# A decoder layer on one core: cross-attention's probability x value product made one unit after its transposes, memory probabilities transposed into a score bank

## The chip, the cores and the metric

The kernel runs as one program on one core of one Trainium2 chip. Time is device microseconds of a whole execution. Its engines, as the profile names them: PE is TensorE (PEld its weight loads), DVE is VectorE, ACT is ScalarE, POOL is GpSimd, SP is SyncE, which issues the loads and stores.

## What is computed

One decoder layer on x of 2 x 512 tokens of width 128, in float32, with a layer norm after each of three parts: causal self-attention with relative positions (16 heads of 8), cross-attention, and a mixture of 8 experts with capacity 128. The change lies in cross-attention, whose keys are the 512 tokens and 32 memories:

```python
mu = jnp.mean(x, axis=-1, keepdims=True)
var = jnp.mean(jnp.square(x - mu), axis=-1, keepdims=True)
xn = (x - mu) * jax.lax.rsqrt(var + EPS) * ln_g + ln_b
q = _split_heads(xn @ Wq)
kv = xn @ Wkv
k = _split_heads(kv[..., :INNER])
v = _split_heads(kv[..., INNER:])
mem = _split_heads(memories @ Wm)
k = jnp.concatenate([k, mem], axis=2)
v = jnp.concatenate([v, mem], axis=2)
dots = jnp.einsum('bhid,bhjd->bhij', q, k) * scale
attn = jax.nn.softmax(dots, axis=-1)
out = jnp.einsum('bhij,bhjd->bhid', attn, v)
```

There are 16 heads of 64 and a batch of 2.

## The kernel before

Every engine has its own program, written out by hand in order; they meet at semaphores. Self-attention comes first, then cross-attention, then the experts.

Cross-attention works on pairs of heads (8 pairs a batch, head 0 on partitions 0 to 63 and head 1 on 64 to 127) and, for each pair, on four tiles of 128 queries. One pair and one tile is a unit: 64 units, `u` from 0 to 63, four of them (`it` 0 to 3) a group. `slot` is u where the code is written out, and None inside the hardware loops. Unit u's code on PE begins with the scores of unit u+1 (`scores_b`, L765 to 778), so that the softmax of u+1 runs beside the transposes and the product of u.

The PSUM banks are given out by hand: 0 to 3 hold the scores (two banks of 272 columns for each head), 4 and 5 the transposed token probabilities of head 0 and 1, 6 the product's result in columns 0 to 127 and the transposed memory probabilities in columns 128 to 255, 7 the projections.

What each engine does in unit u:
- PE (`unit`, L874 to 950): scores of u+1, once both exponentials of u are done; four transposes of head 0 once POOL has normalised it; four of head 1 once DVE has; the memory projection of the next pair (it 0, L744 and L745, bank 6); the transpose of the 2 x 32 memory columns (L587, 64 columns); a piece of the projections of a later pair (K in it 0, V in halves in it 1 and 2, Q in it 3; L735 to L737, L761); then waits for three copies (v_evb, v_evm, a_evb) and makes the product: L944 with the memories, eight of L947 with the tokens, all into one 128 x 128 result.
- DVE (`unit`, L1227 to 1271): maximum of head 0 of u+1 (L1142); copy of head 0's transposes (`probT_b[0]`, L1235); copy of the memory transpose (`probTm`, L1241); in it 0 the memory pieces (L1126 to L1133); maximum of head 1; two reciprocals (L1148); normalising head 1 (L1152); then K's or Q's low part (L1137, L1121), a weight split (L1259) and, in a few units, layer-norm steps (L1085 to L1095).
- ACT (`unit`, L527 to 544): copy of head 1's transposes (L439, as soon as they are there), both exponentials of u+1 (L484), copy of the product's result into `outT_b` (shown as prob_a, whose memory it is), copy of a projection.
- POOL: normalises head 0 of u+1 (L344).

An fp32 matmul shows in the trace as two records. In unit 32 (`slot == NU`) PE also makes the first batch's output projection (L908, 64 records), and the last four units make the second's in pieces (`wo_b`, L871). Layer norms 2 and 3 stand in units 0 to 2, layer norm 4 in units 32 and 34.

## Time and profile before

| | us |
|---|---|
| median of 3 runs | 649.95 |
| lowest, highest | 646.73, 650.46 |
| the profiled execution | 648.77 |
| its span in the trace | 646.3 |
| PE busy in the span | 560.4 |
| DVE, ACT, POOL busy | 406.0, 279.1, 211.5 |

The span begins with the first recorded instruction and ends with the last; 2.5 us of the profiled execution lie around it. Busy time is the union of an engine's instructions; a matmul's end is modelled, so PE's busy time contains the tails of its pipeline. Idle time is read in front of the instruction that waited, with the instruction that released it.

### The profile page before, as it was taken

How to read it: one execution, taken by the hardware profiler on the slowest of the kernel's cores; microseconds unless marked ns; L12 is line 12 of the kernel's file. 1: busy time of each engine (PE TensorE's matmuls, PEld its weight loads, DVE VectorE, ACT ScalarE, POOL GpSimd, SP SyncE). 2: the span in 40 equal slices, each digit the busy share in tenths (PEclk: the TensorE clock that was granted, in tenths of full speed). 3: DMA queues.
4: the chain of work that ended last, by engine and by line, in shares of the span. 5: the costliest groups of instructions: out<-in, count | busy, mean ns of one | idle time of the engine just before them, and what ended most of it. 6: DMA issues, size and time to landing. Idle time of an engine off the chain costs nothing.

```text
span 646.3 us, 13799 instructions
## 1 busy us (share of the span) xinstructions
PE 560.4 (87%) x5051; PEld 432.7 (67%) x5051; DVE 406.0 (63%) x1177; ACT 279.1 (43%) x776; POOL 211.5 (33%) x350
## 2 busy tenths in 40 slices
PE   5899998989998989877898998899788998889983
PEld 3676666767766666556776776778666777778641
DVE  4344554454565655568677777774777777776456
ACT  1323233333333344334555555554455555555242
POOL 4344455465455545413111212111211212111124
PEclk9778888898888899987999999999999999999997
DMA  4100000000000000000000000000000000000001
GB/s 132 40 2 2 1 1 1 2 1 2 1 2 1 1 1 18 1 1 17 9 11 17 16 16 18 13 7 17 18 1 18 17 16 16 2 2 2 1 0 33
DMA packets 15753, 7.69 MB, mean 12 GB/s; under 512 B 2305, under 2 KB 15698, under 8 KB 15698
## 3 DMA queue, kind: packets, MB, share of 16 engines
q1 hardware_dynamic: 14898, 6.68, 3.8%
q8 instruction: 35, 0.57, 0.4%
q10 hardware_dynamic: 800, 0.27, 0.2%
q14 instruction: 20, 0.16, 0.1%
HBM read 6.41 MB, written 0.53 MB: 11 GB/s over the span
## 4 chain that ended last, share of the span: by engine, by line
PE 64%; DVE 18%; ACT 9%; issue 6%; POOL 1%; DMA 1%; DVEq 0%; ACTq 0%; POOLq 0%; SPq 0%
PE bank L587 15%; PE bank L664 9%; PE bank L947 8%; PE bank L671 6%; PE bank L775 5%; PE bank L707 4%; DVE stat_b L1142 4%; PE bank L944 4%; PE bank L640 3%; DVE probT_b L1235 2%; ACT prob_a L468 2%; ACT prob_b L484 2%; DVE stat_a L1074 2%; ACT probT_b L439 1%; PE bank L976 1%
## 5 line engine op out<-in xcount | busy, mean ns | idle before, releaser
L344 POOL TENSOR_SCALAR prob_b<-prob_b,stat_b 128x544 f32<-128x544 f32 x64 | 45.9, 718 | 243.2 <-DVE stat_b L1148 243.2
L468 ACT ACTIVATE prob_a<-bank,stat_a 128x488 f32<-128x488 f32 (+42 forms) x128 | 60.3, 474 | 131.9 <-DVE stat_a L1074 131.9
L484 ACT ACTIVATE prob_b<-bank,stat_b 128x544 f32<-128x544 f32 x128 | 90.4, 711 | 34.5 <-DVE stat_b L1142 33.5
L363 POOL TENSOR_SCALAR prob_a<-prob_a,stat_a 128x488 f32<-128x488 f32 (+42 forms) x128 | 60.8, 481 | 130.6 <-DVE stat_a L1079 130.6
L1142 DVE TENSOR_REDUCE stat_b<-bank 128x1 f32<-128x544 f32 x128 | 91.5, 715 | 11.5 <-PE bank L775 11.0
L1074 DVE TENSOR_REDUCE stat_a<-bank 128x1 f32<-128x488 f32 (+42 forms) x128 | 50.8, 420 | 69.5 <-PE bank L674 69.2
L439 ACT ACTIVATE probT_b<-bank 128x512 f32<-128x512 f32 x64 | 38.2, 597 | 106.4 <-PE bank L587 106.4
L587 PE MATMUL bank<-ident,prob_b 128*128 128x128 f32 (+1 forms) x576 | 81.4, 283 | 0.0
L947 PE MATMUL bank<-probT_b,v_pair 128*64 128x128 f32 x1024 | 70.7, 281 | 0.0
L587 PEld LDWEIGHTS bank<-ident,prob_b 128*128 128x128 f32 (+1 forms) x576 | 61.7, 140 | 12.9 <-issue 5.9
L587 PE MATMUL bank<-ident,prob_a 128*128 128x128 f32 (+3 forms) x320 | 63.1, 332 | 1.2 <-POOL prob_a L363 1.2
L664 PE MATMUL bank<-kT_high,q_heads_high 128*128 128x488 f32 (+42 forms) x128 | 46.9, 366 | 18.5 <-ACT prob_a L468 13.4
L947 PEld LDWEIGHTS bank<-probT_b,v_pair 128*64 128x64 f32 x1024 | 55.1, 137 | 7.7
L944 PE MATMUL bank<-probTm,vm_pair 64*128 64x128 f32 x128 | 29.7, 312 | 34.0 <-DVE k_low L1133 14.6
L944 PEld LDWEIGHTS bank<-probTm,vm_pair 64*128 64x128 f32 x128 | 18.8, 184 | 51.6 <-DVE probT_b L1235 28.3
L1148 DVE RECIPROCAL stat_b<-stat_b 128x1 f32<-128x1 f32 x128 | 20.8, 162 | 51.2 <-ACT prob_b L484 50.7
L587 PEld LDWEIGHTS bank<-ident,prob_a 128*128 128x128 f32 (+3 forms) x320 | 41.1, 157 | 11.0 <-issue 9.2
L1215 DVE COPY probT_a<-bank 128x512 f32<-128x512 f32 (+3 forms) x40 | 27.4, 685 | 31.1 <-PE bank L587 30.7
L775 PE MATMUL bank<-k_high,q_high 64*128 64x272 f32 x256 | 44.5, 343 | 0.8
L1235 DVE COPY probT_b<-bank 128x512 f32<-128x512 f32 x64 | 43.5, 680 | 1.1 <-PE bank L587 1.1
L664 PEld LDWEIGHTS bank<-kT_high,q_heads_high 128*128 128x128 f32 x128 | 26.6, 208 | 23.5 <-DVE q_pos L1063 20.1
L664 PE MATMUL bank<-kT_low,q_heads_high 128*128 128x488 f32 (+42 forms) x128 | 41.6, 325 | 0.0
(178 smaller groups left out, 1148.3 us busy)
## 6 DMA issues: line engine op xcount, KB each, us to landing
w_pair<-in_L_xattn_Wkv SPq DMA_DIRECT2D x32, 64.0 KB, 1.9
w_pair<-in_L_xattn_Wq SPq DMA_DIRECT2D x16, 64.0 KB, 1.9
w_pair<-in_L_xattn_Wm SPq DMA_DIRECT2D x16, 64.0 KB, 1.9
xwo_sb<-in_L_xattn_Wo SPq DMA_DIRECT2D x1, 512.0 KB
we_sb<-in_L_ffn_W SPq DMA_DIRECT2D x1, 512.0 KB
out_x<-prob_a SPq DMA_DIRECT2D x2, 256.0 KB, 2.5
x_sb<-in_x SPq DMA_DIRECT2D x1, 256.0 KB, 3.6
x_sb<-in_x ACTq DMA_DIRECT2D x1, 256.0 KB, 4.0
```

What stands on the lines that cost most here:

```text
L344: pool.tensor_scalar(row, row, stat_b[:, 2, 0:1], 1.0, ALU.mult, ALU.mult).then_inc(g_nb, 1)
L363: pool.tensor_scalar(row, row, stat_a[:, 2, gg % 2, t:t + 1], 1.0, ALU.mult, ALU.mult).then_inc(g_na, 1)
L468: act.activation(prob_a[gg % 2][:, t, 0:n], bank[:, t, 0:n], ACT.Exp, bias=stat_a[:, 0, gg % 2, t:t + 1], scale=1.0, accum_out=stat_a[:, 1 ...
L484: act.activation(prob_b[i][:, h, :].rearrange("p (c n) -> p c n", c=2), bank[:, 2 * h:2 * h + 2, 0:KH], ACT.Exp, bias=stat_b[:, 0, h:h + 1 ...
L587: return pe.transpose(out, in_, ident[0:k, 0:k])
L664: pe.matmul(bank[:, t, 0:n], q_heads[q][k][:, rows], keys[b][:, 0:n], start=(m == 0), stop=False, skip_group_check=True)
L775: last = pe.matmul(bank[:, 2 * h + c, 0:KH], q[k][OWN[h], it * P:(it + 1) * P], keys[k][OWN[h], KEYS_FROM[h] + c * KH:KEYS_FROM[h] + (c + ...
L944: pe.matmul(bank[:, 6, 0:P], vm_pair[k][:], probTm[:], start=True, stop=False, skip_group_check=True)
L947: last = pe.matmul(bank[OWN[h], 6, 0:P], v_pair[k][:, c, OWN[h]], probT_b[h][:, c, :], start=False, stop=(c == T - 1), tile_position=(0, X ...
L1074: dve.tensor_reduce(stat_a[:, 0, gg % 2, t:t + 1], bank[:, t, 0:GI * ORDER[gg % G] + QI * (t + 1)], AX.X, ALU.max, negate=True).then_inc(v ...
L1142: dve.tensor_reduce(stat_b[:, 0, h:h + 1], bank[:, 2 * h:2 * h + 2, 0:KH], AX.XY, ALU.max, negate=True).then_inc(v_maxb, 1)
L1235: dve.tensor_copy(probT_b[0][:], bank[:, 4, :].rearrange("p (c n) -> p c n", n=P)).then_inc(v_evb, 1)
```

## The change

- The product of a unit is made in the next unit's code, after that unit's transposes and projection (`pv_b`), and the last one after the loop. Its result is copied out by ACT one unit later as well (`out_copy`).
- The transposed probabilities have two sets of buffers. They are slices of `probT_a`, which self-attention no longer needs (order and trace call them probT_a); `probTm` is doubled too.
- The memory columns are transposed first, right behind the scores, into columns 272 to 399 of bank 2, beside 272 columns of scores. For that PE waits for both halves of the normalisation. DVE takes the second maximum (which reads bank 2) after this transpose and then copies it; ACT's second exponential waits for that copy, and so do the next scores.
- The transposes of head 0 and 1 wait for the copy of the same bank one unit back.
- The memory projection moves to bank 7 and behind the product in it 0, K to it 1, V whole to it 2; Q stays in it 3. On ACT the exponentials stand first in a unit, then the projection's copy, then head 1's transposes, then the result of the unit before. On DVE the reciprocals stand on both sides of the copy of head 0's transposes, and the memory pieces at the end.
- The first batch's output projection, its residual and layer norm 4 come one unit later.

The diff, cut to its core:

```diff
@@ -90,6 +90,7 @@
+TM_BANK, TM_COLS = 2, slice(KH, KH + P)
...
@@ -182,8 +183,8 @@
         vm_pair = [sb(f"vm_pair{k}", [2 * M, P]) for k in range(2)]
         prob_b = [sb(f"prob_b{i}", [P, 2, KEYS]) for i in range(2)]
         stat_b = sb("stat_b", [P, 3, 2])
-        probT_b = [sb(f"probT_b{h}", [P, T, P]) for h in range(2)]
-        probTm = sb("probTm", [2 * M, P])
+        probT_b = [[probT_a[:, 2 * i + h, :].rearrange("p (c n) -> p c n", n=P) for h in range(2)] for i in range(2)]
+        probTm = [sb(f"probTm{i}", [2 * M, P]) for i in range(2)]
         outT_b = prob_all[:, 0:2, :].rearrange("p k (c n) -> p (k c) n", n=S)
 
         x2T = prob_all[:, 2, 0:TT * P]
@@ -524,23 +525,32 @@
                         copy(probT_a[0:rows_n, t, :], bank[0:rows_n, 5, :], a_eva)
 
 
+            def out_copy(u, p, it):
+
+                act.wait_ge(pe_pvb, u + 1)
+                copy(outT_b[:, bass.ds(p, 1), it * P:(it + 1) * P], bank[:, 6, 0:P].unsqueeze(1), a_ob)
+
             def unit(pg, k, it, slot=None):
 
                 u = pg * 4 + it
-                last = slot == NB * NU - 1
-                act.wait_ge(pe_trb, u * 2 + 2)
-                copy(probT_b[1][:], bank[:, 5, :].rearrange("p (c n) -> p c n", n=P), a_evb)
-                if not last:
+                if slot != NB * NU - 1:
                     exp_b(u + 1, 0, 1 - it % 2)
+                    act.wait_ge(v_evm, u + 1)
                     exp_b(u + 1, 1, 1 - it % 2)
                 if slot == 3:
                     xn_evac(1)
-                act.wait_ge(pe_pvb, u + 1)
-                p = slot // T % NP if slot is not None else pg - pg_row[0]
-                copy(outT_b[:, bass.ds(p, 1), it * P:(it + 1) * P], bank[:, 6, 0:P].unsqueeze(1), a_ob)
-                if it in (0, 2) and (slot is None or slot < NB * NU - T):
-                    piece(pg + 1, 1 - k, (K, None, V)[it])
-                if it == 3 and (slot is None or slot < NB * NU - 2 * T):
+                if it in (1, 2) and (slot is None or slot < NB * NU - T):
+                    piece(pg + 1, 1 - k, (None, K, V)[it])
+                if it == 3 and slot != 3 and (slot is None or slot < NB * NU - 2 * T):
+                    piece(pg + 2, k, Q)
+                act.wait_ge(pe_trb, u * 2 + 2)
+                copy(probT_b[it % 2][1], bank[:, 5, :].rearrange("p (c n) -> p c n", n=P), a_evb)
+                if slot != 0:
+                    if slot is None:
+                        out_copy(pg * 4 + it - 1, pg - pg_row[0] if it else pg - (pg_row[0] + 1), (it - 1) % T)
+                    else:
+                        out_copy(u - 1, (slot - 1) // T % NP, (it - 1) % T)
+                if slot == 3:
                     piece(pg + 2, k, Q)
 
...
 
                 if u is not None:
                     pe.wait_ge(a_expb, u * 2 + 2)
+                    if not isinstance(u, int) or u > 0:
+                        pe.wait_ge(v_evm, u)
                 if it == 0:
                     pe.wait_ge(v_pj, pg * V_PJ + V_PJ)
                 for c in range(2):
@@ -871,85 +884,102 @@
...
+            def transposes_mem(u, it):
+
+                pe.wait_ge(g_nb, u + 1)
+                pe.wait_ge(v_nb, u + 1)
...
+                transpose_to(bank[0:2 * M, TM_BANK, TM_COLS],
+                             prob_b[it % 2][:].rearrange("p h n -> p (h n)")[:, S:S + 2 * M]).then_inc(pe_trm, 1)
...
+            def transposes_b(it, h):
+
+                for c in range(T):
+                    last = transpose_to(bank[:, 4 + h, c * P:(c + 1) * P], prob_b[it % 2][:, h, TOKENS[h].start + c * P:TOKENS[h].start + (c + 1) * P])
+                last.then_inc(pe_trb, 1)
+            def pv_b(pg, k, it):
+
+                u = pg * 4 + it
+                pe.wait_ge(v_evb, u + 1)
+                pe.wait_ge(v_evm, u + 1)
+                pe.wait_ge(a_evb, u + 1)
+                if not isinstance(u, int) or u > 0:
+                    pe.wait_ge(a_ob, u)
+                if it == 0:
+                    pe.wait_ge(a_pj, pg * A_PJ + A_PJ)
+                pe.matmul(bank[:, 6, 0:P], vm_pair[k][:], probTm[it % 2][:], start=True, stop=False, skip_group_check=True)
+                for c in range(T):
+                    for h in range(2):
...
+                last.then_inc(pe_pvb, 1)
+
             def unit(pg, k, row, it, slot=None):
 
                 u = pg * 4 + it
+                projects = slot is None or slot < NB * NU - T
...
                 if it < T - 1:
                     scores_b(pg, k, it + 1, u)
                 elif slot != NB * NU - 1:
                     scores_b(pg + 1, 1 - k, 0, u)
+                transposes_mem(u, it)
...
                 for h in range(2):
...
-                    pe.wait_ge((g_nb, v_nb)[h], u + 1)
-                    if h == 1 and slot != 0:
-                        pe.wait_ge(a_ob, u)
...
-                    if h == 1 and it == 0 and (slot is None or slot < NB * NU - T):
-                        piece(pg + 1, 1 - k, (slot + T) // NU if slot is not None else row, MEM, 6)
...
+                    if slot != 0:
+                        pe.wait_ge((v_evb, a_evb)[h], u)
+                    transposes_b(it, h)
...
+                    pe.wait_ge(v_oa, 2 * NB * G)
+                    pe.wait_ge(a_pj, A_PJ + A_Q)
...
+                    wo_a(1)
...
-                if slot is None or slot < NB * NU - T:
-                    if it < T - 1:
-                        piece(pg + 1, 1 - k, ahead(1), (K, V, V)[it], tiles=range(2 * it - 2, 2 * it) if it else ())
...
+                if slot == NU + 1:
+                    pe.wait_ge(a_pj, (NP + 1) * A_PJ + A_Q)
...
+                if projects and it in (1, 2) and slot != NU + 1:
+                    piece(pg + 1, 1 - k, ahead(1), (None, K, V)[it])
+                if it == T - 1 and slot != 3 and (slot is None or slot < NB * NU - 2 * T):
+                    piece(pg + 2, k, ahead(2), Q)
...
-                pe.wait_ge(v_evb, u + 1)
-                pe.wait_ge(v_evm, u + 1)
-                pe.wait_ge(a_evb, u + 1)
...
-                pe.matmul(bank[:, 6, 0:P], vm_pair[k][:], probTm[:], start=True, stop=False, skip_group_check=True)
...
+                        wo_b(range(NP - 2), (0, ))
+                    else:
+                        if it == 1:
+                            pe.wait_ge(a_ob, u - 1)
+                            wo_b((NP - 2, ), (0, ))
+                        wo_b(range(NP - 1), (it, ))
+                if it:
+                    pv_b(pg, k, it - 1)
+                elif slot != 0:
+                    pv_b(pg - 1, 1 - k, T - 1)
+                if projects and it == 0:
+                    if slot == 0:
+                        pe.wait_ge(v_za, 2)
+                    piece(pg + 1, 1 - k, ahead(1), MEM)
                 if slot == 3:
                     pe.wait_ge(a_xn, 2)
-                    q_of_next()
+                    piece(pg + 2, k, ahead(2), Q)
+                if slot == NU + 1:
+                    pe.wait_ge(v_zb, 1)
+                    piece(pg + 1, 1 - k, ahead(1), K)
 
@@ -1231,25 +1262,26 @@
                 projects = slot is None or slot < NB * NU - T
                 if not last:
                     max_b(u + 1, 0)
+                dve.wait_ge(pe_trm, u + 1)
+                if not last:
+                    max_b(u + 1, 1)
+                dve.tensor_copy(probTm[it % 2][:], bank[0:2 * M, TM_BANK, TM_COLS]).then_inc(v_evm, 1)
+                if not last:
+                    recip_b(u + 1, 0, 1 - it % 2)
                 dve.wait_ge(pe_trb, u * 2 + 1)
-                dve.tensor_copy(probT_b[0][:], bank[:, 4, :].rearrange("p (c n) -> p c n", n=P)).then_inc(v_evb, 1)
+                dve.tensor_copy(probT_b[it % 2][0], bank[:, 4, :].rearrange("p (c n) -> p c n", n=P)).then_inc(v_evb, 1)
+                if not last:
+                    recip_b(u + 1, 1, 1 - it % 2)
                 if slot == 0:
                     residual_a(1)
-                if slot == NU:
+                if slot == NU + 1:
                     residual_b(0)
-                dve.wait_ge(pe_trb, u * 2 + 2)
-                dve.tensor_copy(probTm[:], bank[0:2 * M, 6, P:2 * P]).then_inc(v_evm, 1)
-                if projects and it == 0:
-                    piece(pg + 1, 1 - k, MEM, 6)
-                if not last:
-                    max_b(u + 1, 1)
-                if not last:
-                    recip_b(u + 1, 0, 1 - it % 2)
-                    recip_b(u + 1, 1, 1 - it % 2)
-                if projects and it == 0:
+                if projects and it == 1:
                     piece(pg + 1, 1 - k, K)
                 if it == T - 1 and (slot is None or slot < NB * NU - 2 * T):
                     piece(pg + 2, k, Q)
+                if projects and it == 0:
+                    piece(pg + 1, 1 - k, MEM)
                 if slot in SPLIT_XN:
                     b = SPLIT_XN.index(slot)
...
-                if slot == NU:
+                if slot == NU + 1:
                     ln_begin(4, row_tiles(z, 0))
-                if slot == NU + 2:
+                if slot == NU + 3:
                     ln_apply(4, row_tiles(z, 0), row_tiles(x2, 0))
 
             for b in range(NB):
```

PE, a unit with it 0 behind its scores, in the part of the program that is written out. Before:

```order
L587 MATMUL bank<-ident,prob_b 128x128 x8
L744 MATMUL bank<-ctxT,w_pair 128x32
L745 MATMUL bank<-w_pair,ctxT 32x128
L587 MATMUL bank<-ident,prob_b 64x128
L735 MATMUL bank<-xn_high,w_high 128x512
L736 MATMUL bank<-xn_low,w_high 128x512
L737 MATMUL bank<-xn_high,w_low 128x512
L944 MATMUL bank<-probTm,vm_pair 128x128
L947 MATMUL bank<-probT_b,v_pair 64x128 x8
```

After; the last two rows are the next unit's scores:

```order
L598 MATMUL bank<-ident,prob_b 64x128
L598 MATMUL bank<-ident,prob_b 128x128 x8
L911 MATMUL bank<-probTm,vm_pair 128x128
L914 MATMUL bank<-probT_a,v_pair 64x128 x8
L757 MATMUL bank<-ctxT,w_pair 128x32
L758 MATMUL bank<-w_pair,ctxT 32x128
L788 MATMUL bank<-k_high,q_high 128x272 x2
L788 MATMUL bank<-k_low,q_high 128x272 x2
```

The 64-column transpose is now first, the product (L911, L914) is that of the unit before, the memory projection stands behind it and the K projection is gone to the next unit.

DVE, the unit with it 0, from its first maximum on. Before:

```order
L1142 TENSOR_REDUCE stat_b<-bank 128x1
L1235 COPY probT_b<-bank 128x512
L1241 COPY probTm<-bank 64x128
L1126 CAST k_high<-bank 64x32 x2
L1128 COPY vm_pair<-bank 32x64 x2
L1133 TENSOR_TENSOR k_low<-bank,k_high 64x32 x2
L1142 TENSOR_REDUCE stat_b<-bank 128x1
L1148 RECIPROCAL stat_b<-stat_b 128x1 x2
L1152 TENSOR_SCALAR prob_b<-prob_b,stat_b 128x544
L1137 TENSOR_TENSOR k_low<-bank,k_high 128x512
```

After:

```order
L1173 TENSOR_REDUCE stat_b<-bank 128x1 x2
L1268 COPY probTm<-bank 64x128
L1179 RECIPROCAL stat_b<-stat_b 128x1
L1272 COPY probT_a<-bank 128x512
L1179 RECIPROCAL stat_b<-stat_b 128x1
L1183 TENSOR_SCALAR prob_b<-prob_b,stat_b 128x544
L1157 CAST k_high<-bank 64x32 x2
L1159 COPY vm_pair<-bank 32x64 x2
L1164 TENSOR_TENSOR k_low<-bank,k_high 64x32 x2
```

Both maxima now stand together, the memory copy directly behind them, the copy of the token transposes (L1272) between the reciprocals, and the memory pieces (L1157 to L1164) behind the normalisation.

## Rows read from the trace of the kernel before

**Rows 1.** Busy time by stretch: each engine's us (instructions), granted clock, DMA share, GB/s.

```profile
279.06:308.03 28.97, 23.56 (x189) 19.21 (x185) 21.45 (x66) 11.14 (x27) 6.97 (x8) 0.82 0.03 10
308.03:442.86 134.83, 121.02 (x1221) 97.44 (x1220) 100.81 (x259) 75.12 (x188) 26.28 (x36) 1.00 0.05 15
404.56:423.71 19.15, 17.33 (x177) 13.92 (x175) 14.48 (x38) 10.75 (x27) 3.61 (x6) 1.00 0.06 16
442.86:472.31 29.45, 24.80 (x241) 21.12 (x240) 17.69 (x52) 11.08 (x27) 4.77 (x7) 1.00 0.04 11
472.31:587.46 115.15, 102.89 (x1045) 83.03 (x1043) 86.47 (x222) 64.48 (x162) 20.74 (x30) 1.00 0.04 10
587.46:609.58 22.12, 21.74 (x213) 18.65 (x212) 10.34 (x26) 7.94 (x21) 2.40 (x4) 1.00 0.01 2
```

**Rows 2.** Grouped view, TensorE, 308.03 to 587.46: busy, mean ns, idle before.

```profile
L944 PE MATMUL bank<-probTm,vm_pair 64*128 64x128 f32 x112 | 25.9, 311 | 29.1 <-DVE k_low L1133 13.7 <-DVE probTm L1241 9.3 <-ACT probT_b L439 5.4
```

**Rows 3.** Timeline of TensorE in one group: start us, us, engine, line, operation.

```profile
406.44 0.31 PE L744 MATMUL bank<-ctxT,w_pair 128*128 128x32 f32 x2
...
407.01 0.30 PE L587 MATMUL bank<-ident,prob_b 128*64 128x128 f32 x1
...
409.04 0.46 PE L944 MATMUL bank<-probTm,vm_pair 64*128 64x128 f32 x2 [1.02 <-DVE k_low L1133]
...
410.54 0.39 PE L775 MATMUL bank<-k_high,q_high 64*128 64x272 f32 x2
...
419.34 0.40 PE L775 MATMUL bank<-k_high,q_high 64*128 64x272 f32 x2
...
420.29 1.20 PE L587 MATMUL bank<-ident,prob_b 128*128 128x128 f32 x9
421.40 0.47 PE L735 MATMUL bank<-xn_high,w_high 128*128 128x512 f32 x1
...
422.27 0.48 PE L944 MATMUL bank<-probTm,vm_pair 64*128 64x128 f32 x2
422.69 1.09 PE L947 MATMUL bank<-probT_b,v_pair 128*64 128x128 f32 x16
423.71 0.40 PE L775 MATMUL bank<-k_high,q_high 64*128 64x272 f32 x2
```

**Rows 4.** Timeline of VectorE in the same group.

```profile
407.56 0.40 DVE L1126 CAST k_high<-bank 64x32 fp32r<-64x32 f32 x2
...
408.92 0.72 DVE L1142 TENSOR_REDUCE stat_b<-bank 128x1 f32<-128x544 f32 x1
...
411.36 0.69 DVE L1137 TENSOR_TENSOR k_low<-bank,k_high 128x512 fp32r<-128x512 f32 x1
...
420.40 0.73 DVE L1142 TENSOR_REDUCE stat_b<-bank 128x1 f32<-128x544 f32 x1 [0.17 <-PE bank L775]
421.04 0.68 DVE L1235 COPY probT_b<-bank 128x512 f32<-128x512 f32 x1
421.64 0.27 DVE L1241 COPY probTm<-bank 64x128 f32<-64x128 f32 x1
...
423.87 0.50 DVE L1152 TENSOR_SCALAR prob_b<-prob_b,stat_b 128x544 f32<-128x544 f32 x1
```

**Rows 5.** Timeline of ScalarE and GpSimd in the same group.

```profile
409.68 0.71 ACT L484 ACTIVATE prob_b<-bank,stat_b 128x544 f32<-128x544 f32 x1 [1.03 <-DVE stat_b L1142]
...
421.53 0.60 ACT L439 ACTIVATE probT_b<-bank 128x512 f32<-128x512 f32 x1 [1.30 <-PE bank L587]
...
422.71 0.71 ACT L484 ACTIVATE prob_b<-bank,stat_b 128x544 f32<-128x544 f32 x1
...
423.21 0.72 POOL L344 TENSOR_SCALAR prob_b<-prob_b,stat_b 128x544 f32<-128x544 f32 x1 [2.07 <-DVE stat_b L1148]
```

**Rows 6.** Timeline of TensorE and VectorE in the first group.

```profile
291.85 0.46 PE L944 MATMUL bank<-probTm,vm_pair 64*128 64x128 f32 x2 [1.69 <-DVE probTm L1241]
...
294.32 2.09 DVE L1095 TENSOR_SCALAR x<-z,moments,rstd 128x128 f32<-128x128 f32 x4
```

More of the change, by code:

```diff
@@ L937, in unit @@
-                pe.wait_ge(v_evm, u + 1)
-                pe.wait_ge(a_evb, u + 1)
-                if it == 0:
-                    pe.wait_ge(a_pj, pg * A_PJ + A_PJ)
-                    if slot is None or slot < NB * NU - T:
-                        pe.wait_ge(v_pj, (pg + 1) * V_PJ + V_MEM)
-                pe.matmul(bank[:, 6, 0:P], vm_pair[k][:], probTm[:], start=True, stop=False, skip_group_check=True)
-                for c in range(T):
-                    for h in range(2):
-                        last = pe.matmul(bank[OWN[h], 6, 0:P], v_pair[k][:, c, OWN[h]], probT_b[h][:, c, :],
-                                         start=False, stop=(c == T - 1), tile_position=(0, XD * h), skip_group_check=True)
```

76 lines of the change are left out of this document (29 added, 47 removed).

## The prediction

> **What bounds the kernel now.** I read the busy times of each engine by stretch first [rows 1]. Cross-attention has 64 units (one head pair, one tile of 128 queries). From the second head pair to the last but one there are 14 groups of four units. One undisturbed group takes 19.15 us, and PE is busy for 17.33 of them, DVE 14.48, ACT 10.75, at a granted clock of 1.00. So PE is close to being the bound and something makes it wait 1.8 us a group. The grouped view says where [rows 2]: all but 1.6 of the 30.7 us that PE idles from 308.03 to 587.46 lies in front of one matmul, L944, the first of the probability x value product: 29.1 us, ended by DVE's k_low (13.7), DVE's probTm (9.3) and ACT's probT_b (5.4). PE transposes a unit's probabilities and then wants to use them at once, but they have to be copied out of PSUM first. The reader sees it in PE's timeline [rows 3]: 1.02 us idle at 409.04 in the unit that also projects the memories; in the unit with the Q projection the projection fills the hole exactly and PE never stops (419.34 to 423.71, 4.37 us).
>
> **One unit on PE, in steps** (start to start [rows 3]): scores 0.95 (419.34 to 420.29), nine transposes 1.11, Q projection 0.87, memory part 0.42, product 1.02: 4.37. Without the projection 3.50. The memory projection costs about 0.65 more (from just before 406.44 to 407.01). The unit with the V projection gets what is left of the group's busy 17.33: 17.33 - 2 x 4.37 - 4.15 = 4.44. The change doubles none of these and removes none. Per group PE still needs 17.3.
>
> **What the change removes.** The product of unit u now stands behind the transposes (and the projection) of unit u+1. Its copies (0.68 on DVE, 0.60 on ACT [rows 4, 5]) have a whole unit to finish in, and buffers are doubled, so the wait before L944 goes. I cost the wait on the doubled buffers, on the bank-6 result being copied out one unit later and on the moved memory, K and V pieces at nothing as long as a unit on PE lasts over 4 us; each of them is asked for at least 1 us after it is due.
>
> **What the change adds: is there another loop as long as the unit?** I follow one unit from the start S of its scores [rows 3 to 5].
> - DVE's first maximum starts at S+1.06 (419.34 to 420.40) and lets the next go 0.64 later; so the second at S+1.70, and the memory copy, now right behind it, at S+2.34, done at S+2.61. The second maximum now also waits for the memory transpose, since that shares bank 2. PE issues it at S+0.95, directly behind the scores, and one transpose takes 0.3: it is there by S+1.3, before DVE wants it.
> - ACT no longer copies the transposes first. The first exponential starts 0.76 after its maximum (408.92 to 409.68), S+1.82. The second waits for the memory copy (same bank): S+2.65. The next scores start 0.86 after the second exponential starts (409.68 to 410.54): not before S+3.51.
> - The second normalising multiply starts 1.16 after the second exponential (422.71 to 423.87) and lasts 0.50: done at S+4.31. That is the new wait on PE: the memory transpose is now the first instruction behind the scores, and waits for both halves' normalisation at once, with eight transposes, a projection, the product and the next scores queued behind it. Its turn is one unit plus 0.95 later, at S+5.05 in the shortest unit (4.1). Cover: 0.7 us.
> - What stands behind the multiply on DVE pushes the next maximum: the K and Q pieces (0.69) end at about S+5.0 against a maximum due at S+5.4: nothing. The memory piece takes 1.36 (407.56 to 408.92) and ends at S+5.67, the maximum being due at S+4.1+1.06 = S+5.16: 0.5 late. The next unit's scores then can follow after 3.51+0.5 = 4.0, and PE needs 4.37 there (K projection): still covered.
>
> So every loop (3.51, 4.0) is shorter than PE's unit (4.1 to 4.44), PE becomes the bound without gaps, and a group should take 17.3.
>
> **The sum, stretch by stretch** [rows 1].
> - The 13 ordinary groups, 308.03 to 442.86 and 472.31 to 587.46: their PE idle time is (134.83 - 121.02) + (115.15 - 102.89) = 26.1 us. All goes: -26.1.
> - The group with the first batch's output projection, 442.86 to 472.31, 29.45 against 24.80 busy. The long projection (24.80 - 17.33 = 7.5) stays. Layer-norm work on DVE in pieces of up to 2.09 us [rows 6] still stands in front of a maximum there; of each such piece the loop's slack of 0.4 to 0.9 hides a part. I keep 1.5 of the 4.65: -3.1.
> - The first group, 279.06 to 308.03: 28.97 against 23.56. One product (0.42 + 1.02 = 1.44) leaves it by the shift. If no wait goes, it is -1.4; if all go, -6.8. Here PE waits 1.69 us at 291.85 for DVE [rows 6], which has 21.45 us of work in this stretch; in the new order the layer norms delay the scores through the maxima, no longer the product too. I take -3.8.
> - The tail, 587.46 to 609.58: PE is busy 21.74 of 22.12, nothing to gain, and the product that was shifted out of the first group is paid here, with no work beside it: +1.5.
>
> Sum: -26.1 - 3.1 - 3.8 + 1.5 = -31.5. The profiled execution took 648.77 us (1.2 under the median of the three runs shown, inside their spread), so 648.77 - 31.5 = **617.3 us**, 4.9% less.
>
> **A rule against it.** POOL's normalisation (0.72, at 423.21) ends about where DVE's multiply begins (423.87) [rows 4, 5], and that multiply takes 0.50 whether or not the two touch by some hundredths. How they go when they overlap fully no row here shows. The Trainium skill's page "SBUF — State Buffer", section "Who interferes with whom", says that DVE in a two-port mode and GpSimd exclude each other for a whole instruction, and names tensor_scalar among those that can. In the new order POOL's work starts earlier while ACT's second exponential also does, so the two stay 0.8 us apart as I count; by the rule a shift of either would add up to one POOL instruction to the multiply.
>
> **Rivals.**
> 1. *The wait moves to the transposes.* The multiply is late by one POOL instruction, 0.72: done at S+5.03, against a turn of S+5.05. With the memory piece's 0.5 on top it is S+5.5 in the K unit against S+5.32, and every latency that I have too short comes on top. For: cover is only 0.7 us, and two normalisations are now one wait. Against: multiply and POOL do not overlap in my count. Price: some 0.7 us a group, 14 x 0.7 = 10: about 628.
> 2. *The exponential loop becomes the bound.* If the loop of 3.51 is really about 4.5 (ACT's order: a projection's copy, then probT, then the shifted output, all before the next first exponential), units last 4.5 to 4.9 and a group 18.5: -0.65 x 14 - 3.8 + 1.5 = -11.4: 637. For: two exponentials now depend on a DVE copy between them. Against: 0.9 us of slack by rows 4 and 5.
> 3. *Slower.* One mechanism: the chain memory transpose -> second maximum -> memory copy -> second exponential -> multiply -> next memory transpose closes on itself, because the multiply stands behind DVE's copy of the transposes. From S+0.95 to S+4.31 and 0.1 of signalling it is 3.45. If that copy (0.68) lies in it in full and the multiply waits out a POOL instruction (0.72), it is 4.85 a unit, over the present mean of 19.15 / 4 = 4.79, the point from which it decides; with the memory piece's 1.36 once a group, 20.8 a group: 14 x 1.6 + 1.5 = +24: 673. Against: by rows 3 and 4 the copy's transposes are ready at S+1.6, long before DVE comes to it at S+2.8.
> 4. *It does not do what it says:* the product's wait was covered by another equal one, time as before. Against: the unit at 419.34 shows PE running through scores, transposes, projection and product in 4.37 without a stop.
>
> **How the numbers follow.** Chances: forecast 0.73, rival 1 0.12, rival 2 0.07, rival 3 0.05, rival 4 0.03. A difference over 1% (6.5 us) is about what can be told from no change. Forecast, rivals 1 and 2 are faster by over 1%: 0.92, of which I move 0.01 to slower for what I have not seen: 0.91; same 0.03; slower 0.06. Low end: the first group gives all of its 6.8 (-3.0 more), the group of the output projection keeps nothing (-1.5): 612.8, and 1 less since PE's modelled ends count as busy: 612. High end: rival 1 and part of rival 2: 632.
>
> **What would show it.** Right: an ordinary group takes 17.2 to 17.5 us with PE busy over 97%; the idle time before the memory matmul of the product falls from 29.1 to under 2; POOL, ACT and DVE busy times are unchanged; ACT's first exponential starts about 0.8 after its maximum; the tail is about 1.5 longer. Wrong: PE idle before the 64-column transpose, released by DVE's multiply or POOL (rivals 1, 3); PE idle before the scores, released by ACT's exponential (rival 2). The forecast fails if a unit's multiply ends later than its next-but-one scores.

## The result, and the profile after

| | before | after |
|---|---|---|
| median, us | 649.45 | 612.23 |
| lowest to highest | 646.73 to 650.46 | 608.96 to 621.73 |
| the profiled execution | 648.77 | 611.86 |
| its span | 646.3 | 610.1 |
| PE busy in the span | 560.4 | 553.2 |
| DVE, ACT, POOL busy | 406.0, 279.1, 211.5 | 404.8, 277.0, 211.6 |

The ratio of after to before is 0.942, with an interval of 0.936 to 0.947: 5.8% less. A second series, on another chip (the experiment e9 below), gave 614.07 us and 0.946 (0.940 to 0.951). Some executions are granted a lower clock than the others and take longer (here 621.73 us at 0.91, against 608.96 to 612.59 at 0.93), so all ratios leave them out, and of the profiles of experiments e3 and e6, taken in such executions (0.914 and 0.909), only stretches at a clock of 1.00 are read. The forecast was 617.3 us with a range down to 612.0: the direction and the wait that goes came out, and the gain was larger than forecast, so large that the first median lies at the very end of the range.

**By stretch.** The window view of the kernel after, cut at the same places of the program as [rows 1] (the third row is one group of four units). Columns as there: stretch, its length, busy time of PE, PEld, DVE, ACT and POOL with instruction counts, granted clock, DMA share, GB/s.

```profile
276.52:302.79 26.27, 21.47 (x172) 17.49 (x168) 21.51 (x66) 10.64 (x26) 6.97 (x8) 0.81 0.04 11
302.79:421.58 118.79, 118.67 (x1220) 96.73 (x1220) 100.58 (x260) 74.43 (x189) 26.59 (x36) 1.00 0.06 17
332.54:349.47 16.93, 16.93 (x176) 13.82 (x174) 14.30 (x39) 10.64 (x28) 3.61 (x5) 1.00 0.06 16
421.58:446.87 25.29, 24.59 (x240) 21.06 (x239) 16.61 (x49) 10.85 (x28) 4.63 (x6) 1.00 0.04 12
446.87:548.30 101.43, 101.27 (x1043) 82.48 (x1041) 85.94 (x224) 62.89 (x161) 20.69 (x29) 1.00 0.04 12
548.30:572.22 23.92, 23.07 (x231) 19.69 (x230) 10.52 (x26) 8.88 (x23) 2.40 (x4) 1.00 0.01 1
```

An ordinary group went from 19.15 to 16.93 us, and PE is now busy in all of it. Against [rows 1] the two long stretches give 134.83 - 118.79 = 16.0 and 115.15 - 101.43 = 13.7 us. The group of the output projection gives 4.2, the first group 2.7, and the tail costs 1.8. What lies ahead of and behind these stretches holds none of the change and gave 2.5 us and took 1.2. Together: -36.2 us of span.

**The wait.** The row that held 29.1 us of idle time [rows 2], and the others that could have taken it over, in the grouped view of PE after, 302.79 to 548.30:

```profile
L598 PE MATMUL bank<-ident,prob_b 128*128 128x128 f32 x448 | 58.1, 273 | 0.0
L788 PE MATMUL bank<-k_high,q_high 64*128 64x272 f32 x224 | 38.2, 337 | 0.9 <-ACT prob_b L485 0.7
...
L911 PE MATMUL bank<-probTm,vm_pair 64*128 64x128 f32 x112 | 27.2, 323 | 0.0
L598 PE MATMUL bank<-ident,prob_b 128*64 128x128 f32 x56 | 16.7, 298 | 0.0
```

The product (L911) shows no idle time in front of it, nor do the transposes (L598; the row with 128*64 is that of the memory columns, which now stand first and wait for both halves of the normalisation), and the scores (L788) 0.9 us in 245. The wait has gone and no other of its size has taken its place.

**PE in two units**, the one with the Q projection and the one with the memory projection, from the timeline after (start, us, engine, line, operation):

```profile
332.54 0.39 PE L788 MATMUL bank<-k_high,q_high 64*128 64x272 f32 x2
...
333.49 1.17 PE L598 MATMUL bank<-ident,prob_b 128*64 128x128 f32 x9
334.42 0.48 PE L746 MATMUL bank<-xn_high,w_high 128*128 128x512 f32 x1
...
335.29 0.48 PE L911 MATMUL bank<-probTm,vm_pair 64*128 64x128 f32 x2
...
336.73 0.40 PE L788 MATMUL bank<-k_high,q_high 64*128 64x272 f32 x2
...
337.68 1.17 PE L598 MATMUL bank<-ident,prob_b 128*64 128x128 f32 x9
338.78 0.48 PE L911 MATMUL bank<-probTm,vm_pair 64*128 64x128 f32 x2
...
340.22 0.41 PE L757 MATMUL bank<-ctxT,w_pair 128*128 128x32 f32 x2
...
340.90 0.39 PE L788 MATMUL bank<-k_high,q_high 64*128 64x272 f32 x2
```

The reader is to compare the first unit step by step with the same one in [rows 3] (419.34 to 423.71). Scores to transposes 0.95, as before. Transposes to projection 0.93; it was 1.11 (420.29 to 421.40). Projection to product 0.87 and the product 1.44, as before. The unit takes 4.19 instead of 4.37, although the same instructions stand in it and neither timeline shows PE idle. This 0.18 leads to the part of the prediction that was wrong, and it is followed below.

**The softmax chain** beside the unit that starts at S = 336.73: DVE, then ACT and POOL, from the same timeline:

```profile
337.79 1.35 DVE L1173 TENSOR_REDUCE stat_b<-bank 128x1 f32<-128x544 f32 x2 [0.28 <-PE bank L788]
339.06 0.27 DVE L1268 COPY probTm<-bank 64x128 f32<-64x128 f32 x1
...
340.60 0.50 DVE L1183 TENSOR_SCALAR prob_b<-prob_b,stat_b 128x544 f32<-128x544 f32 x1 [0.15 <-DVE stat_b L1179]
...
342.38 1.35 DVE L1173 TENSOR_REDUCE stat_b<-bank 128x1 f32<-128x544 f32 x2
```

```profile
338.55 0.71 ACT L485 ACTIVATE prob_b<-bank,stat_b 128x544 f32<-128x544 f32 x1 [1.33 <-DVE stat_b L1173]
...
339.44 0.71 ACT L485 ACTIVATE prob_b<-bank,stat_b 128x544 f32<-128x544 f32 x1
...
339.75 0.72 POOL L345 TENSOR_SCALAR prob_b<-prob_b,stat_b 128x544 f32<-128x544 f32 x1 [3.47 <-DVE stat_b L1179]
```

First maximum S+1.06, memory copy S+2.33, exponentials S+1.82 and S+2.71, multiply done S+4.37. The transposes that need it start at 341.85 (340.90 + 0.95), 0.75 after it ends. The next maximum, behind the memory pieces, starts at 342.38, 0.42 later than its own S+1.06.

### The profile page after: what moved, and what is told of

Its sections match the earlier page's. It is cut to its first block, busy times and chain, and to the rows that moved or that the text cites. A ratio compares the mean times of both kernels' runs of the same rounds, so it can differ in the third digit from the quotient of the medians.

```text
span 610.1 us, 13907 instructions
## 1 busy us (share of the span) xinstructions
PE 553.2 (91%) x5051; PEld 429.0 (70%) x5051; DVE 404.8 (66%) x1177; ACT 277.0 (45%) x776; POOL 211.6 (35%) x350
## 4 chain that ended last, share of the span: by engine, by line
PE 81%; DVE 9%; ACT 4%; issue 3%; POOL 1%; DMA 1%; POOLq 0%; SPq 0%; DVEq 0%; ACTq 0%
PE bank L598 20%; PE bank L675 10%; PE bank L914 10%; PE bank L788 9%; PE bank L682 6%; PE bank L718 5%; PE bank L911 4%; PE bank L651 3%; ACT prob_a L469 2%; PE bank L773 2%; PE bank L1007 2%; DVE stat_a L1105 2%; PE bank L685 1%; DVE stat_b L1173 1%; DVE q_pos L1094 1%
## 5 line engine op out<-in xcount | busy, mean ns | idle before, releaser
L1173 DVE TENSOR_REDUCE stat_b<-bank 128x1 f32<-128x544 f32 x128 | 86.7, 718 | 21.7 <-PE bank L788 20.8
L598 PE MATMUL bank<-ident,prob_b 128*128 128x128 f32 (+1 forms) x576 | 76.9, 280 | 0.0
L440 ACT ACTIVATE probT_a<-bank 128x512 f32<-128x512 f32 (+2 forms) x104 | 61.7, 593 | 21.1 <-PE bank L598 21.1
L914 PE MATMUL bank<-probT_a,v_pair 128*64 128x128 f32 x1024 | 70.1, 279 | 0.0
L598 PEld LDWEIGHTS bank<-ident,prob_b 128*128 128x128 f32 (+1 forms) x576 | 61.5, 140 | 9.9 <-issue 5.4
L598 PE MATMUL bank<-ident,prob_a 128*128 128x128 f32 (+3 forms) x320 | 62.0, 327 | 1.2 <-POOL prob_a L364 1.2
L914 PEld LDWEIGHTS bank<-probT_a,v_pair 128*64 128x64 f32 x1024 | 54.7, 137 | 7.8 <-issue 0.2
L788 PE MATMUL bank<-k_high,q_high 64*128 64x272 f32 x256 | 44.1, 340 | 4.9 <-ACT prob_b L485 4.6
L598 PEld LDWEIGHTS bank<-ident,prob_a 128*128 128x128 f32 (+3 forms) x320 | 40.4, 155 | 11.1 <-issue 9.2
L1272 DVE COPY probT_a<-bank 128x512 f32<-128x512 f32 x64 | 43.1, 674 | 0.2 <-PE bank L598 0.2
L675 PE MATMUL bank<-kT_high,q_heads_low 128*128 128x488 f32 (+42 forms) x128 | 41.4, 324 | 0.0
L718 PE MATMUL bank<-probT_a,v_sb 128*32 128x128 f32 (+3 forms) x640 | 38.3, 316 | 3.4 <-ACT probT_a L440 2.5
L682 PE MATMUL bank<-toep_high,q_pos 64*128 64x264 f32 (+19 forms) x256 | 41.1, 335 | 0.0
```

The source lines that it names most:

```text
L440: act.activation(out, in_, ACT.Copy).then_inc(done, 1)
L598: return pe.transpose(out, in_, ident[0:k, 0:k])
L675: pe.matmul(bank[:, t, 0:n], q_heads[q][k][:, rows], keys[b][:, 0:n], start=(m == 0), stop=False, skip_group_check=True)
L682: pe.matmul(bank[:, t, near:n], q_pos[gg % 2][half, q, pair, :], band[half, BAND - n + near:BAND], start=False, stop=False, skip_group_che ...
L718: last = pe.matmul(bank[32 * q:32 * q + 32, 6, 0:P], v_sb[b][0:rows_n, c, 32 * q:32 * q + 32], moving, start=(c == 0), stop=(c == chunks(g ...
L788: last = pe.matmul(bank[:, 2 * h + c, 0:KH], q[k][OWN[h], it * P:(it + 1) * P], keys[k][OWN[h], KEYS_FROM[h] + c * KH:KEYS_FROM[h] + (c + ...
```

## The experiments

Each is made from the kernel before or the kernel after by the edit shown. "Seven groups" is the stretch from the second group's first unit to the ninth's, 134.83 us before and 118.79 after; in both it has no layer norms and no output projection, and it is read where a whole run is too coarse.

**e1: the memory part alone.** Before, with the memory columns transposed first into bank 2; the product stays in its own unit, and DVE and ACT keep their order.

```diff
+                pe.wait_ge(g_nb, u + 1)
+                pe.wait_ge(v_nb, u + 1)
+                transpose_to(bank[0:2 * M, TM_BANK, TM_COLS], ...)
                 for h in range(2):
...
-                    if h == 1:
-                        last = transpose_to(bank[0:2 * M, 6, P:2 * P], ...)
```

> The kernel before with only the memory part of the change: the 64-column transpose goes first behind the scores, into bank 2; the product stays in its own unit. Theory (the gain is the product's wait that went; the memory transpose's new place only makes PE's run of transposes 0.18 us shorter where a projection follows): the wait before the product stays, an ordinary group stays at 18.8 to 19.2 us, execution 644 to 650. Rival (the memory transpose alone freed the softmax and gave a large part): group under 18.3, execution under 637.

647.67 us, ratio 0.9985 (0.994 to 1.003). Its window row of the seven groups, and its row of the product's first matmul in the grouped view of PE (306 to 585):

```profile
305.30:439.48 134.18, 120.92 (x1219) 97.22 (x1218) 101.11 (x259) 75.07 (x188) 26.30 (x36) 1.00 0.05 15
```

```profile
L947 PE MATMUL bank<-probTm,vm_pair 64*128 64x128 f32 x112 | 25.9, 311 | 28.1 <-DVE k_low L1136 12.6 <-DVE probTm L1244 9.4 <-ACT probT_b L440 5.4
```

The wait is all there: 28.1 us, with the same three releasers. Moving the memory columns is worth nothing by itself.

**e2: the shift without the memory part.** After, with the memory columns back in bank 6. The product of the unit before may then be made only when this unit's memory transpose has been copied out of the same bank.

```diff
-TM_BANK, TM_COLS = 2, slice(KH, KH + P)
+TM_BANK, TM_COLS = 6, slice(P, 2 * P)
...
-                pe.wait_ge(v_evm, u + 1)
+                pe.wait_ge(v_evm, u + 2)
```

> The changed kernel with the memory transpose in bank 6 again, beside the product's result: the product of the unit before must then wait for DVE's copy of this unit's memory transpose, at S+2.6 to 2.9 of its unit. Theory: PE reaches the product at S+2.8 or later in the units with a projection (nothing lost) and at S+2.0 in the memory unit, so 0.7 to 0.9 us a group, 10 to 13 us in all: 621 to 625, PE idle before L911. Rival (the bank does not matter, PE's order alone does): within 2 us of the changed kernel's 612.

632.35 us, ratio 0.975 (0.966 to 0.984), more than expected. Window row of the seven groups and one row of PE's timeline:

```profile
306.81:433.44 126.63, 119.33 (x1221) 96.74 (x1220) 100.01 (x261) 73.70 (x189) 26.61 (x36) 1.00 0.06 16
```

```profile
345.96 0.48 PE L910 MATMUL bank<-probTm,vm_pair 64*128 64x128 f32 x2 [0.60 <-DVE probTm L1269]
```

The grouped row of that matmul, 310 to 570:

```profile
L910 PE MATMUL bank<-probTm,vm_pair 64*128 64x128 f32 x112 | 26.8, 319 | 15.6 <-issue 9.9 <-DVE probTm L1269 5.7
```

7.8 us of the 16.0 that the seven groups had gained are gone, 1.1 a group; PE stands in front of the product again, this time for DVE's memory copy, in the units with the memory and the K projection (4.77 and 4.65 us in one group, 4.17 and 4.18 after; the expectation had the first alone). For 9.9 of the 15.6 us the profile names no releaser. So the memory part of the change pays only together with the shift: it is what takes bank 6 out of the product's way. (1.1 x 14 = 15.7 us of the 20 by which its median is longer; in its profile another 4.9 lie ahead of unit 1. Part of them may be its own, since its edit also makes unit 0's memory transpose wait for the last copies of self-attention; see also the last section.)

**e3: the memory transpose behind the others.** After, with PE's 64-column transpose as the last of nine, still in bank 2. This was to tell whether the 0.18 us came from the order of the transposes (64 columns first).

```diff
-                transposes_mem(u, it)
...
                     transposes_b(it, h)
+                transposes_mem(u, it)
```

> The changed kernel with the memory transpose behind the eight token transposes on PE, as before the change. Theory A (my sum was 0.4 us a group too small since the 64-column transpose between 128-column ones costs 0.18 us extra on PE, which its new place behind the scores saves): PE's steps from transposes to projection go back to 1.11, a group to 17.3 to 17.5 us, execution 617 to 621. Theory B (the 0.4 us came only from modelled ends of matmuls counted as busy where PE waits): steps stay at 0.93, group at 16.94 as long as the second maximum, now 0.9 later, still keeps the exponential loop (3.51 + 0.9 = 4.4) beside PE's unit; execution 612 to 615.

619.13 us (622.93 with the executions that the ratio leaves out), ratio 0.952 (0.941 to 0.963). That is in theory A's range, but its step is not: the step from the transposes to the Q projection was 0.96 (414.43 to 415.39), against 0.93 in the kernel after and 1.11 before. The order explains 0.03 of 0.18, and that theory fell. The unit with a V projection shows the same 0.03 without the edit: its step from the transposes is 1.04 before (415.95 to 416.99) and 1.01 after (346.04 to 347.05). The place in front has a value of its own: the seven groups take 2.6 us more,

```profile
313.41:434.84 121.43, 120.69 (x1219) 97.39 (x1218) 99.17 (x259) 73.43 (x188) 26.64 (x36) 1.00 0.06 16
```

nearly all of it in the unit with the K projection (4.56 us in one group, 4.18 after). The trace says where in that group. DVE's second maximum and all that follows it come later, so the memory pieces, out of bank 7, end at 354.39, and the K projection, which needs that bank, starts at 354.44, 1.12 behind the first transpose; after, they end at 342.35 and it starts at 342.77, 0.92 behind. The other 0.16 is in front of the next scores (356.93), 0.85 behind the start of the second exponential (356.08).

**e5: ACT's order.** After, with ACT copying head 1's transposes ahead of the exponentials, as before. The rival here was that much of the gain is ACT's new order and not the shift.

```diff
+                act.wait_ge(pe_trb, u * 2 + 2)
+                copy(probT_b[it % 2][1], ...)
                 if slot != NB * NU - 1:
                     exp_b(u + 1, 0, 1 - it % 2)
```

> The changed kernel with ACT's old order: it copies head 1's transposes before both exponentials. Theory (with the product shifted no loop is near PE's unit): first exponential at about S+2.6 in place of 1.8, next scores possible from S+4.2, so PE waits at most 0.1 to 0.3 us a unit: group 17.0 to 17.8, execution 612 to 622. Rival (the gain is ACT's order, exponentials first): most of the gain goes, over 635.

622.65 us, ratio 0.963 (0.953 to 0.972).

```profile
300.55:422.70 122.15, 121.18 (x1219) 97.03 (x1219) 97.97 (x259) 72.44 (x189) 26.28 (x36) 1.00 0.06 16
```

3.4 us in seven groups, some 0.5 a group, nearly all in the unit with the K projection (4.61 us in one group, 4.18 after), at the same two places as in e3: the projection starts at 341.62, 0.06 behind the end of DVE's memory pieces. The order matters, but in these groups it is a fifth of the gain. The new places of the K, V and memory projections were not tested by themselves.

**e8: the hidden wait.** Before, with the next pair's weights split into w_high and w_low one unit earlier, on DVE and POOL.

```diff
-                if it == 2 and (slot is None or slot < NB * NU - 2 * T):
+                if it == 1 and (slot is None or slot < NB * NU - 2 * T):
```

> The kernel before with the weight split for the next projections (DVE's w_high, POOL's w_low) one unit earlier, at it 1. It tests why the unit with the Q projection took PE 4.37 us before and 4.19 after the change. Theory (the Q projection waited for POOL's w_low, which ended at 421.14, 0.23 before the projection's first weight load, hidden in the trace under the modelled ends of the transposes): the step from transposes to Q projection falls from 1.11 to about 0.93, though the unit stays at 4.3 for its evacuation loop. Rival (the 64-column transpose's old place costs 0.18): the step stays at 1.11.

First what the kernels before and after show of this split; it is POOL's w_low, and the first weight load of the Q projection. Before:

```profile
420.41 0.73 POOL L399 TENSOR_TENSOR w_low<-w_pair,w_high 128x256 fp32r<-128x256 f32 x1 [0.81 <-DVE w_high L1259]
```

```profile
421.37 0.19 PEld L735 LDWEIGHTS bank<-xn_high,w_high 128*128 128x128 f32 x1
```

After:

```profile
332.96 0.74 POOL L400 TENSOR_TENSOR w_low<-w_pair,w_high 128x256 fp32r<-128x256 f32 x1 [1.02 <-DVE w_high L1291]
```

```profile
334.39 0.19 PEld L746 LDWEIGHTS bank<-xn_high,w_high 128*128 128x128 f32 x1
```

Before, w_low ends at 421.14, 0.85 behind the start of PE's transposes, and the weight load follows it by 0.23. After, it ends at 333.70, 0.21 behind their start, and the load comes when the transposes let it. In e8 the split is out of the way (POOL's w_low at 417.68):

```profile
421.79 1.20 PE L587 MATMUL bank<-ident,prob_b 128*128 128x128 f32 x9
422.75 0.48 PE L735 MATMUL bank<-xn_high,w_high 128*128 128x512 f32 x1
...
423.77 0.46 PE L944 MATMUL bank<-probTm,vm_pair 64*128 64x128 f32 x2
```

The step falls from 1.11 to 0.96, as expected: before, PE had waited for POOL. The records don't show it as idle time, because the modelled ends of the transposes (420.29 + 1.20 = 421.49) run past the start of the projection (421.40). The Trainium skill's page "Perfetto Trace Analysis", section "Tensor Engine Instruction (MATMUL, LD_WEIGHTS)", says that the end shown for a TensorE instruction is computed from its size and is no measurement; this trace agrees. In the kernel before the 0.15 us bought nothing (652.02 us in a single run, against a median of 646.9 for the kernel before; seven groups 134.75): projection to product grew from 0.87 to 1.02, since there the copies were the next thing to be waited for (ACT's ends at 423.63, the product's first weight load starts at 423.74). With the product shifted nothing takes the 0.15 back.

**e4: layer norms spread.** After, with batch 2's layer norms taken from units 0 to 2 to units 0, 2, 20 and 22 (and the transposes and the Q piece that use them from 3 to 23), to see whether the first group's rest was theirs.

```diff
-                if slot == 1:
+                if slot == 2:
                     ln_apply(2, row_tiles(z, 1), x1[1])
+                if slot == 20:
                     ln_begin(3, x1[1])
-                if slot == 2:
+                if slot == 22:
                     ln_apply(3, x1[1], x1n)
```

> The changed kernel with the layer norms of the second batch, which stand in units 0 to 2, spread: the first norm's two steps in units 0 and 2, the second's in units 20 and 22, and the transposes that follow in unit 23 in place of 3. Theory (the first group gained only 2.7 us since these steps hold up the maxima, 0.94 and 3.00 us of PE idle at 288 and 295): PE idle before the scores falls from 4 to about 1 us in the first units and at most 1 us comes in units 20 to 24; first five units about 3 us shorter, execution 607 to 611. Rival (the wait there has another cause, or comes back in units 20 to 24): no difference.

610.53 us, ratio 0.944 (0.940 to 0.948), not to be told from the kernel after. In the profile the first group took 20.74 us, against 26.27 after and 25.50 in the second profile of the same kernel (e9), and the seven groups rose by 3.1, more than the 1 expected: three units in them took 5.30, 5.90 and 4.58 in place of 4.37, 4.19 and 4.18. So 4.8 to 5.5 us left the first group and 3.1 came back. What is left of waits there is mostly the layer norms', and more than half of it moves with them.

**e6: the product's memory matmul last.** After, with the 64-row matmul (probTm x vm_pair) behind the eight 128-row ones, so that it stands beside the scores, whose matmuls have 64 rows too.

```diff
-                pe.matmul(bank[:, 6, 0:P], vm_pair[k][:], probTm[it % 2][:], start=True, stop=False, ...)
                 for c in range(T):
...
+                last = pe.matmul(bank[:, 6, 0:P], vm_pair[k][:], probTm[it % 2][:], start=False, stop=True, ...)
```

> The changed kernel with the product's memory matmul (64 rows of the array, 128 columns) behind the eight token matmuls, next to the scores, which use the array the same way. Theory (PE has no gap left, so only PE's own steps count, and each change of the shape in which the array is used costs some hundredths of a us; one fewer a unit): units 0.05 to 0.2 us shorter, 3 to 12 us in all, execution 600 to 609. Rival (the shapes cost nothing): same as the changed kernel within 2 us.

605.37 us, ratio 0.935 (0.931 to 0.939), in the expected range. Its seven groups, at a granted clock of 1.00, are 3.9 us shorter than the 118.79 after:

```profile
308.76:423.62 114.86, 114.74 (x1218) 95.16 (x1217) 100.11 (x259) 73.55 (x188) 26.61 (x36) 1.00 0.06 17
```

**e7: e4 and e6 together.**

> Both edits together, memory matmul of the product last and layer norms spread. If both theories hold the gains add: 4 to 14 us under the changed kernel, execution 598 to 608. If PE's shapes cost nothing and the norms do, 607 to 611.

603.6 us, ratio 0.934 (0.931 to 0.938), on one chip with e4 and e6. It beats the kernels before and after; from e6 alone (0.931 to 0.939) it can't be told.

**e9 and e10: the changed kernel and e7 once more**, on one chip.

> The changed kernel once more, beside the kernel before and beside the version with both additions on one chip. Theory (PE needs 16.94 us in an ordinary group, of which the 0.18 us of waiting for POOL's w_low under the Q projection's first weight load is gone): about 611 us, ratio 0.94 to 0.945; ordinary group 16.9 to 17.0 us, step from the transposes to the Q projection 0.93 to 0.96. Rival (the 5 us by which the first measurement was below the forecast were a fast run): 616 to 618 us, ratio 0.95, a group of 17.3.

> The changed kernel with the memory matmul of the product last and the layer norms of batch 2 spread, beside the changed kernel on the same chip. Theory (64-row matmuls of the product and of the scores overlap where no 128-row matmul stands between them: 0.15 to 0.2 us in three of four units): 7 to 9 us below the changed kernel, ratio to the kernel before 0.93 to 0.936, group 16.3 to 16.4 us. Rival (the difference was that of two chips): within 3 us of the changed kernel.

614.07 us, ratio 0.946 (0.940 to 0.951), and 604.60 us, ratio 0.930 (0.924 to 0.936). Together the two additions are worth 9.5 us, a little more than the 7 to 9 expected. The seven groups of the changed kernel came out the same to the hundredth:

```profile
306.14:424.93 118.79, 118.67 (x1221) 96.73 (x1220) 100.64 (x260) 74.43 (x189) 26.56 (x36) 1.00 0.06 17
```

so the rival (that the first series had come out short by chance) holds for no more than what lies outside them. The end of a product in e10, from PE's timeline:

```profile
344.77 1.09 PE L913 MATMUL bank<-probT_a,v_pair 128*64 128x128 f32 x16
345.79 0.37 PE L915 MATMUL bank<-probTm,vm_pair 64*128 64x128 f32 x1
345.80 0.39 PE L788 MATMUL bank<-k_high,q_high 64*128 64x272 f32 x1
346.01 0.27 PE L915 MATMUL bank<-probTm,vm_pair 64*128 64x128 f32 x1
346.03 0.28 PE L788 MATMUL bank<-k_low,q_high 64*128 64x272 f32 x1
...
346.97 1.17 PE L598 MATMUL bank<-ident,prob_b 128*64 128x128 f32 x9
```

The first score matmul starts 0.01 behind the memory matmul, and from there two rows of scores run 0.23 apart. The memory matmul uses rows 0 to 63; head 1's scores use rows 64 to 127 and need not wait for it, head 0's follow (which row is which head is read from the spacing, not from a record). From the product's start to the next transposes it is 2.20 us; after, it was 335.29 to 337.68 = 2.39. The gain of 0.19 comes in three units of four: where the memory projection stands between, there is none.

Is it this overlap that saves the 0.19? The unit with the K projection speaks against it. There the scores start only when both records of the memory matmul are under way:

```profile
352.93 1.09 PE L913 MATMUL bank<-probT_a,v_pair 128*64 128x128 f32 x16
353.96 0.48 PE L915 MATMUL bank<-probTm,vm_pair 64*128 64x128 f32 x2
354.18 0.39 PE L788 MATMUL bank<-k_high,q_high 64*128 64x272 f32 x2
...
355.13 1.17 PE L598 MATMUL bank<-ident,prob_b 128*64 128x128 f32 x9
```

From the product's start to the next transposes it is 2.20 again, with scores of the usual 0.95. What all units fit is the theory written down for e6: between a 128-row projection and 128-row token matmuls the memory matmul took 0.42 (335.29 to 335.71), beside the 64-row scores it takes 0.22, so a change between 64 and 128 rows costs PE some 0.1 us (an estimate: 0.19 for two changes fewer). In the unit with the memory projection the number of changes stays the same, and so does the time. No run separates the two causes further.

## Why the prediction was right or wrong

- **What bounds the kernel.** Right: the wait before L944 was the 29.1 us, and it is gone in full (0.0).
- **The failed step: "Per group PE still needs 17.3".** It needs 16.93. The term was mis-sized by taking PE's busy time for its need. Measured against priced: memory 4.17 for 4.15, K 4.18 for 4.37, V 4.39 for 4.44, Q 4.19 for 4.37. The unit in which "PE never stops" (4.37) was not one without a wait: it held 0.15 us for POOL's w_low, under the modelled ends of the transposes (e8), and 0.03 for their order. The other 0.22 of the 0.40 a group is not in that unit, and no run isolates it; the rows point at the same modelled ends, which run on into the waits before L944 and count as busy there. In a unit with half a V projection the record of four V matmuls ran 0.61, while eight of them need 0.98 from start to start, some 0.49 for four. So about 0.12 of that wait was counted as busy (an estimate from these rows, the first from before, the others from after):

```profile
416.99 0.61 PE L761 MATMUL bank<-w_pair,xnT 128*128 128x128 f32 x4
```

```profile
347.05 1.06 PE L773 MATMUL bank<-w_pair,xnT 128*128 128x128 f32 x8
348.03 0.48 PE L911 MATMUL bank<-probTm,vm_pair 64*128 64x128 f32 x2
```

- **What that did to the sum.** It called for -26.1 in the 13 ordinary groups, the idle time. It was -29.8: PE's busy time fell by 4.0 as well (121.02 + 102.89 to 118.67 + 101.27), and 0.3 of idle time stayed.
- **The low end** had the first group and the output group in it, and 1 us for the modelled ends, where the 4.0 belonged: with that it would have been 612.8 - 4.0 = 608.8 in place of 612.
- **The loops.** Right to 0.1 us: memory copy S+2.34 and measured 2.33, second exponential 2.65 and 2.71, multiply's end 4.31 and 4.37, the maximum behind the memory piece 0.5 late and 0.42. The cover of 0.7 held (0.75); behind the memory piece it was only 0.35 (multiply done at 345.69, transposes at 346.04), where the prediction's own numbers leave 0.51. Rivals 1 and 3 would have shown idle time at the 128*64 row of L598 (0.0), rival 2 at L788 (0.9), and rival 4 would have left the time as it was.
- **The moved pieces**, each "asked for at least 1 us after it is due": the price of nothing was right, the reserve was not. DVE's memory pieces end 0.42 ahead of the K projection that needs their bank (342.35 and 342.77), and in e3 and e5 that ran out.
- **POOL beside DVE.** POOL's instruction ends at 340.47 and DVE's multiply begins at 340.60 and lasts 0.50: in none of the four units of this group did they meet, so what they would cost each other is still open.
- **Output-projection group.** -3.1, measured -4.2: 0.7 us of wait is left in it.
- **First group.** -3.8, measured -2.7 (-3.5 in e9). The layer norms stand in front of the maxima, as the prediction said, and the scores then wait for the exponentials, 3.00 us here. The 0.8 between the two profiles is the clock of the unit behind that wait: here it was granted 0.62 on average, so for most of it the lower level (1.2 of 2.4 GHz), and took 7.31 us with PE busy throughout; in e9 it was granted 1.00 and took 6.55. DVE, the window of that unit, and PE, after:

```profile
289.66 2.09 DVE L1126 TENSOR_SCALAR x<-z,moments,rstd 128x128 f32<-128x128 f32 x4
...
293.05 1.35 DVE L1173 TENSOR_REDUCE stat_b<-bank 128x1 f32<-128x544 f32 x2
```

```profile
295.48:302.79 7.31, 7.31 (x47) 5.91 (x47) 5.33 (x14) 4.13 (x10) 1.69 (x3) 0.62 0.00 1
```

```profile
295.48 0.60 PE L788 MATMUL bank<-k_high,q_high 64*128 64x272 f32 x2 [3.00 <-ACT prob_b L485]
```

- **Tail.** +1.5, measured +1.8: the last products also wait 0.5 for ACT's copy.
- **What the sum did not have.** It was -31.5; the profiled execution came out at -36.9. Of the 5.4 between them, 3.7 are the ordinary groups, 1.1 the output group, -1.1 the first and -0.3 the tail. The other 2 lie outside the change: 1.4 in the parts of the span that it doesn't touch and 0.7 around the span. These differ between any two executions. In e9 scores 1 start at 280.64 us, where after had 276.52 and before 279.06.

## What to carry to other kernels

A consumer that waits for the evacuation of what its own engine has just made can be cured by making it one unit later, if the buffers are doubled and if nothing newly waits in a bank that it shares; price what shares that bank (here 1.1 us a group). To find what an engine will need once its waits are gone, don't take its busy time: compare the same step from start to start in units of different neighbours, and take the shortest. Put matmuls that use half the rows beside each other, with no full-row ones between.

## What the runs showed of the hardware

- A wait of 0.15 us on TensorE was in no idle time of the trace: the start-to-start step showed it, 1.11 us against 0.96 in e8.
- A matmul of 64 rows and 128 columns (fp32, two records) took TensorE 0.42 us between matmuls of 128 rows and 0.22 beside others of 64 rows. By moving it there 0.19 us was saved in three units of each group, 0.19 x 3 x 14 = 8.0 of the 9.5 us by which e10 is below the changed kernel; e6, with this edit alone, shows 3.9 in its seven groups (4.0 by that count).
- Matmuls of 64 rows on different halves of the array overlapped also across two different operations. The Trainium skill's page "TensorE: Matmul & The Clock Gate", Part 3 ("The mechanism"), says that matmuls in different row groups run at once; this trace agrees, with starts 0.01 us apart. The units in which they did not overlap saved the same 0.19.
- The same program, run twice, reached the scores of unit 1 at 276.52 us and at 280.64 us (after and e9); the kernels made from it lie between 273.81 (e5) and 281.40 (e2), leaving e3 and e6 aside. What lies ahead of that point can't be compared between single executions, while the seven groups at a clock of 1.00 took 118.79 us both times.
